# First batch's second norm from a centred residual and centred attention, and experts marked by value replacement with sigmoid weights

### Which function is being tuned?

```python
h = tok(x)                                  # 8x8 patches -> 1024 tokens x 64, plus position
h = h + attn(layernorm(h))                  # 8 heads of 8; kv = k^T v / N, out = q kv, returned as out + q
h = h + ffn(layernorm(h))
def ffn(x):                                 # 16 experts, the best two
    gate_logits = x @ gate_w + gate_b
    topk_vals, topk_idx = top_k(gate_logits, 2)
    topk_w = softmax(topk_vals)
    hid = relu(einsum('bsh,ehf->bsef', x, w1) + b1)
    out = einsum('bsef,efh->bseh', hid, w2) + b2
    moe = sum(topk_w * take(out, topk_idx))
    return layernorm(x + moe) * gamma + beta
```

### What does the change do?

Batch 0's second norm: the matrix `am` has its row means subtracted, as two diagonal 64x64 blocks, so that attention comes out centred; it is added to the centred tokens `hcen` in place of `h`. ACT squares the result, DVE sums the squares, and no mean has to be subtracted. What was left out of `h2` is put back later on POOL, from the means that four small matmuls make. Batch 1 keeps the former norm. The matmuls on ones from this stage on are 10 in place of 20.

The choice of experts, both batches: `match_replace` marks the two best values in place of `max_index`, a comparison with the expert numbers and two weighted sums; the weights come from ACT's Sigmoid in place of a power on POOL and a reciprocal. Four small activations ask for a function ahead of time (`load_table_of`).

```diff
+            # POOL, at the start: memsets of logit, best, own_rows and am[0]; and later
+            def restore_means():
...
+                nc.gpsimd.tensor_tensor(mean_h[:, :], blocks(h[0])[:, :, 0], blocks(hcen[0])[:, :, 0],
+                                        ALU.subtract).then_inc(mean_h_ready, 1)
...
+                nc.gpsimd.tensor_tensor(blocks(h2[0]), blocks(h2[0]), per_block(offsets), ALU.add).then_inc(h2_restored, 1)
...
-                nc.gpsimd.tensor_tensor(egap[k][:, :], euler, gap[k][:, :], ALU.pow).then_inc(egap_ready, 1)
...
+            def compare_with_best(k):
+                pool.wait_ge(top_ready, k + 1)
+                nc.gpsimd.tensor_tensor(above[k][:, :].rearrange("p (t e) -> p t e", e=NE), logit[k][:, :, 0:NE],
+                                        top[k][:, :, 0:1].to_broadcast([P, T, NE]), ALU.subtract).then_inc(above_ready, 1)
+                nc.gpsimd.tensor_tensor(gap[k][:, :], top[k][:, :, 1], top[k][:, :, 0], ALU.subtract).then_inc(gap_ready, 1)
...
+                if g == 25:
+                    compare_with_best(1)
...
-                if g == 21:
+                if g == 19:
+                    restore_means()
+                if g == 25:
                     add_beta(0)
...
+            # ACT
+            def square_again(half):
+                act.wait_ge(h2_centred, half + 1)
+                nc.scalar.activation(sq2[:, half_of(half)], h2[0][:, half_of(half)], ACT.Square).then_inc(sq2_ready, 1)
...
+            def chances(k):
+                act.wait_ge(spare_gap_ready, k + 1)
+                nc.scalar.activation(chance[k][:, :], spare_gap[k][:, :], ACT.Sigmoid).then_inc(chance_ready, 1)
...
             square_heads(1, 1)
+            mean_rows_of_attention()
+            square_again(0)
+            square_again(1)
+            root_of_squares(0)
+            root_of_squares(1)
+            copy_means()
             copy_ht(1)
-            root_again(0, 0)
-            root_again(0, 1)
             copy_x(0, 0)
             root_of_heads(1)
             copy_x(0, 1)
             root_of_tokens(1)
+            load_table_of(ACT.Sigmoid)
...
                 if g == 3:
+                    chances(0)
                     copy_m(1)
...
+                if g == 19:
+                    load_table_of(ACT.Sqrt)
...
                 if g == 27:
                     copy_x(1, 0)
                     copy_x(1, 1)
+                    load_table_of(ACT.Sigmoid)
                 if g == 33:
+                    chances(1)
...
+                if g == 41:
+                    load_table_of(ACT.Sqrt)
...
+            # DVE, attention_matrix(0)
+                nc.vector.scalar_tensor_tensor(chunks(plain_am), twice(keys_bank[0][:, 0:C]), 1.0 / C, chunks(mask_n),
+                                               ALU.mult, ALU.mult, accum_out=row_sums[:, :]).then_inc(row_sums_ready, 1)
...
+                for n in range(2):
+                    its = slice(n * C, (n + 1) * C)
+                    last = nc.vector.tensor_scalar(am[0][its, its], plain_am[its, its], float(C), row_sums[its, 0:1],
+                                                   ALU.mult, ALU.subtract)
...
+            def add_centred_attention(half):
...
+                    last = nc.vector.scalar_tensor_tensor(h2[0][:, block_of(t)], bank[:, block_of(i)],
+                                                          rstd1[0][:, t:t + 1], hcen[0][:, block_of(t)], ALU.mult, ALU.add)
...
+            def sum_squares_again(half):
+                dve.wait_ge(sq2_ready, half + 1)
+                nc.vector.tensor_reduce(ss2[:, its_blocks(half)], blocks(sq2)[:, its_blocks(half)], AX_X,
+                                        ALU.add).then_inc(ss2_ready, 1)
...
+            def normalise_again(half):
+                its = its_blocks(half)
+                dve.wait_ge(rstd2_ready, half + 1)
+                nc.vector.tensor_tensor(blocks(xn[0])[:, its], blocks(h2[0])[:, its],
+                                        rstd2[0][:, its].unsqueeze(2).to_broadcast([P, T // 2, C]), ALU.mult).then_inc(xn_ready, 1)
...
-                    last = nc.vector.max_index(topi[k][:, t, :], top[k][:, t, :], logit[k][:, t * NE:(t + 1) * NE])
...
+                nc.vector.tensor_copy(best[k][:, :, 0:2], top[k][:, :, 0:2]).then_inc(best_ready, 1)
+                dve.wait_ge(best_ready, k + 1)
+                for t in range(T // 2):
+                    nc.vector.match_replace(marked[k][:, t, :], best[k][:, t, :], logit[k][:, t, :], MARK)
+                dve.wait_ge(gap_ready, k + 1)
+                dve.wait_ge(above_ready, k + 1)
+                nc.vector.scalar_tensor_tensor(experts(spare_gap[k]), experts(above[k]), 2.0, per_block(gap[k], NE),
+                                               ALU.mult, ALU.subtract).then_inc(spare_gap_ready, 1)
+                for t in range(T // 2, T):
+                    last = nc.vector.match_replace(marked[k][:, t, :], best[k][:, t, :], logit[k][:, t, :], MARK)
...
+                nc.vector.scalar_tensor_tensor(experts(gates[k]), marked[k][:, :, 0:NE], MARK, experts(chance[k]),
+                                               ALU.is_equal, ALU.mult).then_inc(gates_ready, 1)
...
             sum_squares(1, 0)
-            add_attention(0, 0)
-            statistics_of_halves(0, 0)
-            statistics(0, 0)
-            add_attention(0, 1)
-            statistics_of_halves(0, 1)
+            add_centred_attention(0)
+            add_centred_attention(1)
+            sum_squares_again(0)
+            sum_squares_again(1)
             invert_again(0, 0)
-            statistics(0, 1)
             normalise_again(0)
...
+            # PE
-            keep_busy(spare, 1)
+            keep_busy(spare, 2)
             attention(0)
             turn_tokens(1)
+            attention_to_means()
+            keep_busy(spare, 2)
+            pe.wait_ge(ss2_ready, 1)
             keep_busy(spare, 1)
-            pe.wait_ge(h2_ready, 1)
+            pe.wait_ge(ss2_ready, 2)
             keep_busy(spare, 2)
...
+            turn_x(0, 0)
             keep_busy(spare, 1)
...
+            turn_x(0, 1)
             keep_busy(spare, 2)
...
-            keep_busy(spare, 4)
             gate_logits(0)
```

More of the change, by code:

```diff
@@ L52 @@
 HALF_PAIRS = TT // 2
-MASK, EYES, EXPERT, EULER = 0, P, 2 * P, 2 * P + NE
-FIXED = EULER + T
+MASK, EYES, FIXED = 0, P, 2 * P
 GATE_W, B1, K_W, V_W, PER_ROW = 0, 2 * NE, 2 * NE + CHUNKS, 2 * NE + CHUNKS + 1, 2 * NE + CHUNKS + 2
 GAMMA, BETA, GATE_B, VECTORS = 0, C, 2 * C, 2 * C + NE
+LROW = NE + 6
+NONE, MARK = -3.4028234e38, 3.4028234e38
 def on_pool(g):
@@ L124, in tower @@
         epsc, warm = sb("epsc", [P, 1]), sb("warm", [P, 1])
+        own_rows, plain_am, row_sums = sb("own_rows", [P, 2]), sb("plain_am", [P, P]), sb("row_sums", [P, 1])
+        mean_rows, attention_means = sb("mean_rows", [P, 2]), sb("attention_means", [P, T])
+        sq2, ss2, mean_h, offsets = sb("sq2", [P, T * C]), sb("ss2", [P, T]), sb("mean_h", [P, T]), sb("offsets", [P, T])
         xin = each("xin", [P, W])
@@ L136, in tower @@
         std2, rstd2, shift2 = (each(x, [P, T]) for x in ("std2", "rstd2", "shift2"))
-        logit, gates = (each(x, [P, T * NE]) for x in ("logit", "gates"))
-        hits, gats = (each(x, [P, 2, T, NE]) for x in ("hits", "gats"))
+        logit, marked = (each(x, [P, T, LROW]) for x in ("logit", "marked"))
+        above, spare_gap, chance, gates = (each(x, [P, T * NE]) for x in ("above", "spare_gap", "chance", "gates"))
         spread = each("spread", [P, TILES, TT, UN, NE])
-        top, topi, topf = each("top", [P, T, 8]), each("topi", [P, T, 8], U32), each("topf", [P, 2, T])
-        gap, egap, gden = (each(x, [P, T]) for x in ("gap", "egap", "gden"))
-        wts = each("wts", [P, 2, T])
+        top, best = each("top", [P, T, 8]), each("best", [P, T, 8])
+        gap = each("gap", [P, T])
         gt = [[sb(f"gt{k}{n}", [P, W]) for n in range(TILES)] for k in range(B)]
@@ L191, in tower @@
             sem(x) for x in ("attended", "h2_ready", "hb_ready", "halves_ready", "stats_ready"))
-        std2_ready, std3_ready, end_std_ready, hits_ready = (
-            sem(x) for x in ("std2_ready", "std3_ready", "end_std_ready", "hits_ready"))
+        std2_ready, std3_ready, end_std_ready = (
+            sem(x) for x in ("std2_ready", "std3_ready", "end_std_ready"))
         rstd2_ready, shift2_ready, xn_ready = sem("rstd2_ready"), sem("shift2_ready"), sem("xn_ready")
         x_turned, x_ready = sem("x_turned"), sem("x_ready")
[L196 to L200, removed]
+        logits_done, logit_ready, top_ready, gap_ready, above_ready, spare_gap_ready, chance_ready = (
+            sem(x) for x in ("logits_done", "logit_ready", "top_ready", "gap_ready", "above_ready",
+                             "spare_gap_ready", "chance_ready"))
+        none_ready, best_ready, marked_ready, gates_ready, g_turned, g_copied = (
```

(160 more changed lines are left out.)

22 lines of the change are left out of this document (2 added, 20 removed).

### What did one profiled run look like?

How to read it: one execution, slowest core, us unless ns; L and a number is a source line. 1 busy time by engine, 2 the same in 40 slices (tenths; PEclk the granted TensorE clock), 3 DMA queues, 4 the chain that set the end, 5 groups by cost and what they waited for, 6 DMA issues and landing times.

```text
span 102.5 us, 1624 instructions; the slowest of 8 cores (100.7 to 102.5 us)
## 1 busy us (share of the span) xinstructions
PE 94.2 (92%) x500; PEld 48.5 (47%) x500; DVE 67.5 (66%) x243; ACT 36.8 (36%) x89; POOL 49.3 (48%) x54
## 2 busy tenths in 40 slices
PE   6869789999999999999999999999999999999920
PEld 6769678878536235333245334323533333324910
DVE  0069897997876999679439895573219616527691
ACT  0053533332886605034970205123412580520240
POOL 2050408303702999997500970956905389655000
PEclk9999999999999999999999999999999999999998
DMA  1958970000000000000000000000000000200002
GB/s 33 196 174 160 261 278 9 6 0 0 0 0 0 0 0 6 0 3 0 3 0 0 0 3 0 0 6 0 0 0 0 0 0 0 109 0 0 0 3 102
DMA packets 2059, 3.47 MB, mean 34 GB/s; under 512 B 385, under 2 KB 1282, under 8 KB 1922
## 3 DMA queue, kind: packets, MB, share of 16 engines
q1 hardware_dynamic: 1474, 2.86, 10.5%
q10 hardware_dynamic: 576, 0.50, 1.7%
HBM read 2.84 MB, written 0.52 MB: 33 GB/s over the span
## 4 chain that ended last, share of the span: by engine, by line
PE 75%; DVE 14%; DMA 4%; issue 3%; ACT 1%; DVEq 0%
PE hid L1100 29%; PE py L1115 15%; PE m L1115 13%; DMA embed_w<-in_tok_w 4%; PE m L1076 2%; PE m L1064 2%; DVE xn L750 2%; DVE h L721 2%; DVE res L953 2%; PE hid L985 1%; DVE halves L728 1%; PE py L1012 1%; PE m L1012 1%; PE m L1149 1%; PE m L1040 1%
## 5 line engine op out<-in xcount | busy, mean ns | idle before, releaser
L820 DVE SCALAR_TENSOR_TENSOR hg<-hid,nb,gt 128x512 f32<-128x512 f32 x35 | 25.5, 746 | 20.0 <-PE hid L1100 10.7
L409 POOL TENSOR_TENSOR hg<-rl,gt 128x512 f32<-128x512 f32 x21 | 26.4, 1278 | 13.8 <-ACT rl L519 10.8
L1100 PE MATMUL hid<-xs,w1f 64*128 64x512 f32 x128 | 32.8, 619 | 0.2 <-DVE hg L820 0.2
L519 ACT ACTIVATE rl<-hid,per_row_sb 128x512 f32<-128x512 f32 x21 | 14.4, 687 | 30.0 <-PE hid L1100 29.1
L1100 PEld LDWEIGHTS hid<-xs,w1f 64*128 64x128 f32 x128 | 11.1, 185 | 18.1 <-issue 12.5
L1115 PE MATMUL py<-hg,w2f 128*64 128x512 f32 (+1 forms) x72 | 16.5, 578 | 0.0
L1115 PE MATMUL m<-hg,w2f 128*64 128x512 f32 (+1 forms) x72 | 14.6, 530 | 0.0
L976 PE MATMUL m<-ones 128*128 128x128 f32 x72 | 11.9, 318 | 1.0 <-POOL ones L317 1.0
L976 PEld LDWEIGHTS m<-ones 128*128 128x128 f32 x72 | 10.6, 222 | 1.5 <-POOL ones L317 1.0
L1115 PEld LDWEIGHTS py<-hg,w2f 128*64 128x64 f32 x72 | 4.6, 136 | 9.2 <-issue 7.8
L1115 PEld LDWEIGHTS m<-hg,w2f 128*64 128x64 f32 x72 | 4.4, 136 | 9.3 <-issue 9.1
(11 more groups left out here) (150 smaller groups left out, 113.4 us busy)
## 6 DMA issues: line engine op xcount, KB each, us to landing
w1f<-in_w SPq DMA_DIRECT2D x1, 1024.0 KB, 9.3
w2f<-in_w SPq DMA_DIRECT2D x1, 512.0 KB, 7.2
xin<-in_patches ACTq DMA_DIRECT2D x1, 256.0 KB, 4.7
pos_in_sb<-in_pos SPq DMA_DIRECT2D x1, 256.0 KB, 5.1
xin<-in_patches SPq DMA_DIRECT2D x1, 256.0 KB, 2.7
out<-res SPq DMA_DIRECT2D x1, 256.0 KB, 2.0
out<-res SPq DMA_DIRECT2D x2, 128.0 KB, 1.8
fixed_sb<-in_fixed ACTq DMA_DIRECT2D x1, 140.0 KB, 3.7
```

The lines of the kernel that those rows point to most:

```text
L409: nc.gpsimd.tensor_tensor(hg[g % HRING][:, :], relued(g)[:, :], gt[k][n][:, :], ALU.mult).then_inc(gated_pool, 1)
L519: nc.scalar.activation(relued(g)[:, :], hid[g % GROUP][:, :], ACT.Relu, bias=b1s[:, c:c + 1]).then_inc(relu_done, 1)
L820: nc.vector.scalar_tensor_tensor(hg[g % HRING][:, :], hid[g % GROUP][:, :], nb1[:, c:c + 1], gt[k][n][:, :], ALU.max, ALU.mult).then_inc(g ...
L1100: nc.tensor.matmul(hid[(g + n) % GROUP][:, :], w1f[rows, pair_of(c)], xs[k][rows, :], start=True, stop=True).then_inc(s_done, 1)
```

### What were the times without the change?

| | us |
|---|---|
| time, median of 3 runs (lowest to highest) | 104.28 (104.06 to 104.41) |
| the profiled execution's own time | 104.31 |
| its span in the trace (slowest core of 8) | 102.5 |
| PE busy / weight loads | 94.2 / 48.5 |
| DVE / ACT / POOL busy | 67.5 / 36.8 / 49.3 |
| first logits matmul of batch 0 starts | 23.84 |
| first `hidden` starts | 24.74 |

### What did the forecast say?

PE was taken to set the end from 24.8 us, so nearly all gain had to come from starting its list earlier: logits at about 22.25 instead of 23.84 us, 1.6 us earlier, giving 102.7 us, from 102.1 to 103.8.

### Did it help?

The edit cost 2.7% of the run time.

| | before | after |
|---|---|---|
| time, median | 104.30 us (104.06 to 104.41) | 107.03 us (106.76 to 107.42) |
| ratio (95% interval) | | 1.0268 (1.0225 to 1.0311) |
| the profiled execution's own time, its span | 104.31, 102.5 | 106.76, 104.9 |
| first logits matmul, first `hidden` (slowest core) | 23.84, 24.74 | 26.06, 27.04 |
| first `hidden` to the end of the span | 77.8 | 77.9 |

What follows compares the result with a forecast made beforehand.

Steps and rivals of the forecast that it cites:

- two small operations on the attention matrix, about 0.45 us by estimate: DVE's chain ahead of the first `hidden`: added operations delay the first addition from 16.94 to 17.4 us.
- their removal: Ahead of the logits: the shorter run of matmuls on ones helps them start at about 22.25 instead of 23.84 us.
- PE does set the end from the first `hidden` on: From 24.8 us PE is busy nearly throughout; DVE or POOL savings behind the first `hidden` buy nothing.
- Squares on ACT, sums and two multiplies: Batch 0's second norm: last `xn` ready at about 21.1 us, where the old one ended near 22.6.
- The choice of experts: Behind the first `hidden`: shorter DVE chain, but PE has other work until the gates come; counted as nothing.
- the 1 to 2 us of powers: POOL, which has slack: loses 1 to 2 us of power operations.
- restoring for about 2: POOL, which has slack: gets about 2 us of restoring work.
- The way named for a slower kernel: First relus on ACT: two more 1.28 us table loads give 2.6 us back, 105.3 us; slower overall had 0.09.

### Why was the prediction wrong?

Forecast were 102.7 us and a gain of 1.6 us; measured were 107.03 us and a loss of 2.7 us.

- **The main cause.** Two small DVE subtractions on the attention matrix wait for POOL, PE is idle meanwhile, and behind that gap PE's clock falls to half on some cores, of which the slowest makes the time. With their operand in PSUM and nothing else changed the clock held on all cores from the attention to the first `hidden` and the kernel took 102.56 us, 1.5% under the kernel before (0.9851) in place of 2.7% over it.
- **The step that failed** is the term "two small operations on the attention matrix, about 0.45 us by estimate". The two subtractions alone took 1.73 us on six cores, 1.20 on one and 2.06 on the slowest, since each lasted until an operation of POOL beside it had ended (1.02 to 1.07 us each). With POOL idle they took 0.51 us, from PSUM beside a busy POOL 0.58. The attention so started 1.78 us later behind the gram matrix's first matmul on the six and 2.08 on the slowest, in place of 0.45. Even without the wait the term was too small: with the operand in PSUM the attention starts 1.03 us after DVE turns to the matrix, in the kernel before 0.35, so it would have been 0.68.
- **What the page before could have told.** POOL's bias products ran right behind that point, 2.04 us for two, and its centring of batch 1's tokens stood ahead of them, so the new operations fell among them. The Trainium skill's page "SBUF — State Buffer", section "Who interferes with whom", says that DVE in a two-port mode, which `tensor_scalar` may enter, and GpSimd take one pair of ports in turn, each for a whole instruction. By that rule a subtraction may wait for a whole product; the trace agrees, with 1.03 us for each where POOL's took 1.02. The Trainium skill's page "VectorE: DVE Perf Modes", section "Why PSUM operands drop a tier", says that the two-port mode needs both of DVE's SBUF read ports, so that an operand in PSUM rules it out; the 0.58 us from PSUM beside a busy POOL agree. The timeline before, where L711 writes the matrix and L1040 is the attention:

```profile
15.79 1.07 POOL L344 TENSOR_TENSOR hcen<-hc,hmc 128x512 f32<-128x512 f32 x1 [2.99 <-DVE hmc L667]
15.84 0.29 DVE L711 TENSOR_TENSOR am<-hid,fixed_sb 128x128 f32<-128x128 f32 x1 [0.19 <-PE hid L1027]
...
16.19 1.16 PE L1040 MATMUL hid<-am,ht 128*128 128x128 f32 x8
16.82 2.04 POOL L359 TENSOR_TENSOR wb<-w2f,per_row_sb 128x512 f32<-128x512 f32 x2
```

- **What was left out of the sum** is PE's clock. The change took ten matmuls on ones from the stage, and the forecast counted their removal only as time saved. Their number wasn't the cause: with the PSUM operand the clock stayed at 1.00 there with the same ten. The gap was: 1.66 to 2.0 us without work ahead of the attention, and then a clock of 0.50 for 3.4 us on one core and 6.8 us on three, while three cores with 1.66 us kept 1.00. With seven more matmuls on ones in the gap and DVE's wait left in place, no core's clock fell there and the kernel took 103.79 us, 0.998 of the kernel before.
- **The account.** The new norm without the wait for POOL is worth −1.5% (0.9851). The wait gives back 1.3% (0.9980 less 0.9851), and the fall of the clock behind it costs 2.9% (1.0268 less 0.9980); each ratio is good to about 0.4%. On a single core, from the gram matrix's first matmul to the first `hidden`, it took 11.5 us before, 10.06 without the wait, 11.14 with it, and up to 14.1 at half clock. The slowest core of the trace had also run at half clock from 8.2 to 11.6 us; two cores that lost it only behind the gap ended 1.0 and 1.6 us sooner. So part of the loss in that trace seems to come of both falls on one core. In the two other executions behind the ratio the slowest core's mean clock was 0.949 and 0.951, near that core's 0.946 and under the 0.961 and 0.962 of those two, which fits, but no trace of these executions shows it.
- **What held.** PE does set the end from the first `hidden` on: 77.8 us before, 77.9 after. Squares on ACT, sums and two multiplies do shorten the norm, by 1.5 us from the gram matrix to the first `hidden` where 1.6 was forecast: from the attention's first matmul on it took 8.56 us before and 6.41 where the clock held, but 9.09 at half clock. The choice of experts counted for nothing, as forecast: the kernel before with that half alone took 104.08 us beside 104.11. POOL lost more than the 1 to 2 us of powers that were named, 3.3 us for the two batches, and got 1.7 us of restoring for about 2; neither counted.
- **The way named for a slower kernel**, more table loads between the relus, didn't occur: the four new loads and the one of before were all, and the first relu waited for PE. The Trainium skill's page "ScalarE: Activation LUTs", section "Table sets: the hidden batching unit", says that cheap functions such as relu, copy and identity are in every set; the trace agrees, with five loads. The slower kernel came by another way, which the range to 103.8 had no room for.

### What carries over to other kernels?

Before a short DVE operation is put on the critical path, look at what POOL does at that moment: from SBUF with a scalar per row it may cost as much as POOL's whole instruction, and reading it from an idle PSUM bank or starting POOL's work behind it brought 4% of the time here (2.7% over the kernel before became 1.5% and 1.4% under it). Count a delay ahead of PE twice, once as the wait and once as the clock that may be lost behind it: here 1.3% and 2.9%. On eight cores look at every core's clock, since one that falls is enough.

### What did the runs show of the hardware?

- A DVE operation with two inputs in SBUF waits for POOL too: the 128x128 `spare_gap` took 0.28 us with POOL idle (batch 0) and 1.17 us beside POOL's 128x512 addition (batch 1) on all eight cores, and on the slowest ended 0.16 us after it. PE was full there, so it cost nothing. The timeline after, around batch 1's:

```profile
59.71 1.26 POOL L419 TENSOR_TENSOR hb<-h,vectors_sb 128x512 f32<-128x512 f32 x1
...
59.96 1.17 DVE L880 SCALAR_TENSOR_TENSOR spare_gap<-above,gap 128x128 f32<-128x128 f32 x1
```

- The same gap didn't cost every core its clock: behind 1.66 us without work it fell on cores 0, 2 and 6 and held on cores 3, 5 and 7. What decides between them wasn't tried.
- In the traces of the change and of four of the five experiments one or two cores of eight also fell to half clock between 8 and 15 us, behind PE's wait for batch 1's patches (1.52 and 2.68 us in the trace of the change). Batch 1's embedding took 2.4 to 2.7 us there in place of 1.46. The one trace of the kernel before shows no fall behind that wait. The choice of experts alone shows one too and was no slower. In these traces only cores with such a fall, or with one behind the gap, have a mean clock of 0.983 or less; in 18 of the 30 executions of the kernel before that the later ratios use, some core has 0.975 or less. So the kernel before seems to lose its clock in this way too; where in the execution, no trace of those shows.
- The clock column isn't the whole record: in the trace with 16 matmuls in the gap batch 1's embedding took 2.64 to 2.72 us on cores 1, 5 and 7, as at half clock, and the column says 1.00. In the kernel before batch 0's embedding took 2.69 us on core 5, the slowest, with 0.50 us for a matmul where core 3 shows 0.31, and there too the column says 1.00. The durations of known matmuls are the check on it.
